# Rebuilding the three expert stages behind a selective-scan stack: layout, order of chunks, and who does which row-wise work

### Which function is being tuned?

```python
def _layernorm(x): ...                       # over the last axis, eps 1e-5; gamma, beta where given
x = x + _layernorm(mamba2(_layernorm(x)))    # x: (1, 8192, 512); two mamba blocks, plus the residual
x = x + _layernorm(soft_moe(_layernorm(x)))

def mamba2(x):                               # the residual of two blocks
    residual = x
    for i in range(2):
        x = _mamba_block(x, ...)             # scan over time, state 16, inner width 1024
    return x + residual

def soft_moe(x):                             # 16 experts x 16 slots = 256 slots
    xn = _layernorm(x) * gamma + beta
    x_unit = xn / max(|xn|, 1e-12)           # mu_unit: the same over axis 0 of mu
    logits = einsum('bnd,des->bnes', x_unit * scale, mu_unit)
    dispatch = softmax(logits, axis=1)       # over the 8192 rows
    combine = softmax(logits over all 256 slots)
    slot_in = einsum('bnd,bnes->besd', xn, dispatch)
    h = gelu(einsum('besd,edh->besh', slot_in, w1) + b1)
    slot_out = einsum('besh,ehd->besd', h, w2) + b2
    return einsum('besd,bnes->bnd', slot_out, combine)
```

### What does the change do?

- The last mamba layer's output is computed with time on partitions (the operands of its matmuls change places), so the logits stage no longer turns it. The input's row constant (`nmr`) is no longer added before a norm that would remove it, and the row constant of the first norm is added at the very end.
- The logits stage has no work on GpSimd in its chunks. VectorE scales and adds in one instruction; ScalarE writes `xh` and the logits; reciprocal square roots are Exp(-0.5 Ln). The order of steps in each engine's program spans five chunks. All loads and stores are issued by SyncE.
- In dispatch the denominators are summed on GpSimd and turned by 8 matmuls at the end; the exponentials of combine are taken here too; the weights are loaded in pieces between chunks; the experts' second layer alternates with the first.
- In combine VectorE reads the mix from PSUM, scales it and adds x1; ScalarE adds the constants and copies the turned exponentials. PSUM holds three halves of a chunk. The first four chunks of x1 are loaded during dispatch.
- The loops are written out.

```diff
-            parts(out, lambda b: (w_out[:, b, o * P:(o + 1) * P], zy[:, b, :]), part, NB)
+            if layer < LAYERS - 1:
+                parts(out, lambda b: (w_out[:, b, o * P:(o + 1) * P], zy[:, b, :]), part, NB)
+            else:
+
+                parts(out, lambda b: (zy[:, b, o * P:(o + 1) * P], w_out[:, b, :]), part, NB)
...
-
-def moe_logits(nc, ctx, d, rstd, nmr, logits, run_top):
-
+def pipelined(eng, depth, step):
...
-        sp.dma_start(mu[:], d["mu"]).then_inc(small_in, 16)
+        def load_x(c):
+            sp.dma_start(x[:, c % 3], d["x"][c].rearrange("j p d -> p j d")).then_inc(x_in[c % 3], 16)
+
+        def load_m(c):
+            sp.dma_start(m[:, c % 2], d["xt"][c + LAYERS * NC]).then_inc(m_in[c % 2], 16)
+
+        sp.dma_start(mu[:], d["mu"]).then_inc(mu_in, 16)
...
+        def step(i, s, live):
+            if live[0] and i + 2 < NC:
+                sp.wait_ge(r_set, i + 1)
+                load_m(i + 2)
+            if live[2]:
+                c = i - 2
+                sp.wait_ge(xh_set, c + 1)
+                sp.dma_start(d["xh"][c], xh[:, s]).then_inc(xh_stored[s], 16)
+            if live[1]:
+                c = i - 1
                 sp.wait_ge(x1_set, c + 1)
-                sp.dma_start(x[:, s], d["x"][bass.ds(c, 1)].rearrange("a j p d -> p (a j) d")).then_inc(x_in[s], 16)
-                sp.wait_ge(ta_set, c * J + 1)
-                sp.dma_start(mt[:], d["xt"][bass.ds(c + LAYERS * NC, 1)].rearrange("a p k t -> (a p) k t")).then_inc(mt_in, 16)
+                sp.dma_start(d["x1"][c], x1[:, 1 - s]).then_inc(x1_stored[1 - s], 16)
...
                 for j in range(J):
-                    dve.wait_ge(ta_set, i * J + (j + 2))
-                    dve.tensor_tensor(r[:, s, j, :], ta[:, j % 2, :], res[:, j, :], ALU.add).then_inc(r_set, 1)
...
+                    at = i * J + j
+                    ins = dve.scalar_tensor_tensor(r[:, s, j, :], x[:, i % 3, j, :], rstd[:, at:at + 1], m[:, s, j, :], ALU.mult, ALU.add)
+                ins.then_inc(r_set, 1)
...
+                dve.wait_ge(mv_set, c + 1)
+                dve.wait_ge(r1_set, c + 1)
+                dve.scalar_tensor_tensor(shift[:, c * J:c * J + J], mv[:, s1, :, 0], -1.0, r1[:, s1], ALU.mult, ALU.mult)
...
+                for j in range(J):
+                    ins = dve.scalar_tensor_tensor(x1[:, s1, j, :], r[:, s1, j, :], r1[:, s1, j:j + 1], x[:, c % 3, j, :], ALU.mult, ALU.add)
+                ins.then_inc(x1_set, 1)
...
-                ins = act.activation(res[:, j, :], x[:, s, j, :], ACT.Identity, scale=rstd[:, bass.ds(c * J + j, 1)],
-                                     bias=nmr[:, bass.ds(c * J + j, 1)])
...
+                for j in range(J):
+                    ins = act.activation(xh[:, s, j, :], x1[:, s, j, :], ACT.Identity, scale=r3[:, s, j:j + 1], bias=nb3[:, s, j:j + 1])
+                ins.then_inc(xh_set, 1)
...
+                act.activation(log1[:], mv[:, s, :, 1], ACT.Ln, bias=eps[:]).then_inc(log1_set, 1)
...
+                act.activation(r1[:, s], log1[:], ACT.Exp, scale=-0.5).then_inc(r1_set, 1)
...
+                for k in range(KD):
+                    act.wait_ge(tb_set, c * KD + k + 1)
+                    act.activation(xnt[:, s, k, :], tb[:, (c * KD + k) % 3, :], ACT.Identity, scale=gamma_t[:, k:k + 1],
+                                   bias=beta_t[:, k:k + 1]).then_inc(xnt_set, 1)
+                act.wait_ge(xnt_set, c * KD + KD)
+                if c > 0:
+                    act.wait_ge(ssq_set, c)
+                act.activation(xsq[:], xnt[:, s], ACT.Square).then_inc(xsq_set, 1)
...
+                act.activation(log3[:], norm_sq[:, c % 2], ACT.Ln).then_inc(log3_set, 1)
+                act.wait_ge(log3_set, c + 1)
+                act.activation(rs[:, c % 2], log3[:], ACT.Exp, scale=-0.5).then_inc(rs_set, 1)
+                act.wait_ge(rs_set, c + 1)
+                act.wait_ge(tl_set, c + 1)
+                for j in range(J):
+                    ins = act.activation(logits[:, c * J + j, :], tl[:, c % 2, j, :], ACT.Copy, scale=rs[:, c % 2, j:j + 1])
+                ins.then_inc(log_set, 1)
...
                 act.wait_ge(mv2_set, c + 1)
-                act.activation(sd2[:], mv2[:, :, 1], ACT.Sqrt, bias=eps[:]).then_inc(sd2_set, 1)
...
-                for j in range(J):
-                    ins = act.activation(r[:, s, j, :], r[:, s, j, :], ACT.Identity, scale=r1[:, j:j + 1], bias=nb1[:, j:j + 1])
-                ins.then_inc(rn_set, 1)
...
-                    act.activation(xnt[:, s1, k, :], tb[:, k % 2, :], ACT.Identity, scale=gamma_t[:, k:k + 1],
-                                   bias=beta_t[:, k:k + 1]).then_inc(xnt_set, 1)
...
         def step(i, s, live):
-            if live[0]:
-                pe.wait_ge(mt_in, i * 16 + 16)
-                for j in range(J):
-                    pe.wait_ge(r_set, i * J + (j + 1))
-                    for k in range(KD):
-                        mm = pe.transpose(ta[:, j % 2, k * P:(k + 1) * P], mt[:, k, j * P:(j + 1) * P], ident[:])
-                    mm.then_inc(ta_set, 1)
+            c = i - 2
             if live[2]:
-                c = i - 2
-                pe.wait_ge(xnt_set, c * KD + (KD + 2))
-                pe.wait_ge(log_set, c + 2)
+                pe.wait_ge(xh_set, c + 1)
+            for k in range(KD):
+                if live[2]:
+                    n = c * KD + k
+                    if n > 2:
+                        pe.wait_ge(xnt_set, n - 2)
+                    for j in range(J):
+                        mm = pe.transpose(tb[:, n % 3, j * P:(j + 1) * P], xh[:, s, j, k * P:(k + 1) * P], ident[:])
+                    mm.then_inc(tb_set, 1)
+                if live[3]:
+                    squares(c - 1, k)
+            if live[2]:
+                if c == 0:
+                    pe.wait_ge(mu_set, 1)
+                if c > 1:
+                    pe.wait_ge(log_set, c - 1)
+                pe.wait_ge(xnt_set, c * KD + KD)
                 for j in range(J):
                     for k in range(KD):
-                        mm = pe.matmul(tl[:, j, :], xnt[:, s, k, j * P:(j + 1) * P], mu[:, k, :], start=k == 0, stop=k == KD - 1)
+                        mm = pe.matmul(tl[:, s, j, :], xnt[:, s, k, j * P:(j + 1) * P], mu[:, k, :], start=k == 0, stop=k == KD - 1)
                 mm.then_inc(tl_set, 1)
-                pe.wait_ge(xsq_set, c + 1)
-                for j in range(J):
-                    for k in range(KD):
-                        mm = pe.matmul(ssq[:, j:j + 1], xsq[:, k, j * P:(j + 1) * P], ones[:, 0:1], start=k == 0, stop=k == KD - 1)
-                mm.then_inc(ssq_set, 1)
-            if live[1]:
-                c, s1 = i - 1, 1 - s
-                pe.wait_ge(xh_set, c + 3)
-                for k in range(KD):
-                    pe.wait_ge(xnt_set, c * KD + (k + 1))
-                    for j in range(J):
-                        mm = pe.transpose(tb[:, k % 2, j * P:(j + 1) * P], xh[:, s1, j, k * P:(k + 1) * P], ident[:])
-                    mm.then_inc(tb_set, 1)
-
...
+        for c in range(NC):
+            pool.wait_ge(e_added, c + 1)
+            pool.wait_ge(e_set, c + 1)
+            pool.tensor_tensor(e_sum[:], e_sum[:], e[:, c % 3], ALU.add).then_inc(e_added, 1)
...
-            i = 2 * pair
-            for s in range(2):
-                sp.wait_ge(summed, i + (s + 1))
-                sp.dma_start(xh[:, s], d["xh"][bass.ds(i + s, 1)].rearrange("a p j d -> (a p) j d")).then_inc(xh_in[s], 16)
+        for c in range(NC):
+            if c > 1:
+                sp.wait_ge(summed, c - 1)
+            sp.dma_start(xh[:, c % 2], d["xh"][c]).then_inc(xh_in[c % 2], 16)
+            if 2 <= c < 2 + KD:
+                sp.dma_start(w1[:, c - 2], d["w1"][:, c - 2]).then_inc(w1_in, 16)
+            if 6 <= c < 10:
+                q = slice((c - 6) * 4, (c - 6) * 4 + 4)
+                sp.dma_start(w2[:, q], d["w2"][:, q]).then_inc(w2_in, 16)
...
+            dve.tensor_tensor(e[:, c % 3], logits[:, c * J:c * J + J, :], top_rep[:].unsqueeze(1).to_broadcast([P, J, SLOTS]),
+                              ALU.subtract).then_inc(diff_set, 1)
+            if c > 1:
+                dve.wait_ge(row_set, c - 1)
+            dve.tensor_reduce(neg_row[:, c % 2], logits[:, c * J:c * J + J, :], AX_X, ALU.max, negate=True).then_inc(row_top, 1)
...
+        act.preload_act_table_set("natural_log_exp_and_others")
+        for c in range(NC):
+            act.wait_ge(diff_set, c + 1)
+            act.activation(e[:, c % 3], e[:, c % 3], ACT.Exp).then_inc(e_set, 1)
+
+            act.wait_ge(row_top, c + 1)
+            for j in range(J):
+                at = c * J + j
+                ins = act.activation(logits[:, at, :], logits[:, at, :], ACT.Exp, bias=neg_row[:, c % 2, j:j + 1],
+                                     accum_out=den_c[:, at:at + 1])
+            ins.then_inc(row_set, 1)
...
-                pe.wait_ge(xh_in[s], i * 8 + 16)
-                for j in range(J):
```

(151 more changed lines are left out.)

621 lines of the change are left out of this document (259 added, 362 removed).

### Where does the old version spend its time?

The page is one execution under the profiler, slowest core; times in us unless marked ns, Lnnn a source line. Parts: engine busy times, 40 slices in busy tenths (PEclk is TensorE's granted clock), DMA queues, the critical chain, the costliest instruction groups (busy, mean ns, idle before and its releaser), DMA issues. The chain is left out here.

```text
span 8068.7 us, 103428 instructions
## 1 busy us (share of the span) xinstructions
PE 7221.5 (89%) x31688; PEld 4128.2 (51%) x31688; DVE 7450.5 (92%) x8498; ACT 5928.7 (73%) x11165; POOL 6709.5 (83%) x2904
## 2 busy tenths in 40 slices
PE   7899999999999999999999999999999999877886
PEld 3555555555555555555555555555555555446752
DVE  3999999999999999999999999999999999976617
ACT  6787788878877877777777777777777777644415
POOL 4999999999999999999999999999999999962103
PEclk9999999999999999999999999999999999887889
DMA  2111111111121111211111111111111111115424
GB/s 84 59 65 65 66 60 65 58 61 57 61 65 65 65 66 60 66 55 58 63 53 53 54 55 55 54 50 54 54 54 47 53 53 54 49 39 199 188 84 156
DMA packets 230099, 549.39 MB, mean 68 GB/s; under 512 B 27024, under 2 KB 27280, under 8 KB 210768
## 3 DMA queue, kind: packets, MB, share of 16 engines
q1 hardware_dynamic: 196304, 458.25, 18.0%
q10 hardware_dynamic: 33280, 84.95, 2.7%
HBM read 441.39 MB, written 101.71 MB: 67 GB/s over the span
## 5 line engine op out<-in xcount | busy, mean ns | idle before, releaser
L1082 POOL TENSOR_TENSOR bu<-w,b_rep 128x1024 f32<-128x1024 f32 x2048 | 4807.3, 2365 | 541.8 <-DVE h L1162 531.3
L1162 DVE TENSOR_TENSOR_SCAN h<-decay,h_last,bu 128x512 f32<-128x512 f32 x3840 | 4814.1, 1274 | 14.0 <-ACT decay L853 14.0
L585 PEld LDWEIGHTS turn<-ident_m,h 128*128 128x128 f32 x16384 | 1948.2, 142 | 2707.8 <-DVE acc L1182 1325.0
L853 ACT ACTIVATE decay<-delta,neg_a 128x512 f32<-128x512 f32 x4096 | 2777.4, 690 | 648.2 <-DVE h L1162 609.6
L585 PE MATMUL turn<-ident_m,h 128*128 128x128 f32 x16384 | 2556.2, 280 | 425.4 <-DVE acc L1182 351.1
L1182 DVE SCALAR_TENSOR_TENSOR acc<-turn,c_now,acc 128x512 f32<-128x512 f32 x3072 | 2243.7, 730 | 71.9 <-ACT c_now L881 43.2
L869 ACT ACTIVATE prod<-turn,c_now 128x512 f32<-128x512 f32 x1024 | 701.0, 685 | 503.4 <-PE turn L585 367.9
L1097 POOL TENSOR_TENSOR prod<-prod 128x1024 f32<-128x1024 f32 x448 | 1057.8, 2361 | 10.6 <-ACT prod L869 10.6
L511 PE MATMUL proj<-x_conv,w_in 128*128 128x512 f32 x2048 | 1041.6, 600 | 4.2 <-ACT x_conv L843 1.0
L511 PE MATMUL proj<-zy,w_out 128*128 128x512 f32 x2048 | 1009.7, 597 | 24.0 <-ACT u L754 20.5
L511 PE MATMUL proj<-conv_in,conv_diag 128*128 128x512 f32 x2048 | 1024.8, 594 | 0.2 <-ACT halo L746 0.2
(11 more groups left out here) (170 smaller groups left out, 6058.5 us busy)
## 6 DMA issues: line engine op xcount, KB each, us to landing
b_rep<-b_rows SPq DMA_DIRECT2D x1024, 256.0 KB, 3.2
x_gate<-xt SPq DMA_DIRECT2D x32, 1024.0 KB, 7.0
xt<-stage ACTq DMA_DIRECT2D x128, 256.0 KB, 2.4
x_conv<-xt SPq DMA_DIRECT2D x31, 1024.0 KB, 6.9
x_gate<-in_x_dram SPq DMA_DIRECT2D x16, 1024.0 KB, 6.7
x_l<-in_x_dram SPq DMA_DIRECT2D x16, 1024.0 KB, 5.9
mt_l<-xt SPq DMA_DIRECT2D x16, 1024.0 KB, 5.7
x<-x_l ACTq DMA_DIRECT2D x16, 1024.0 KB, 6.3
```

The lines of the kernel that those rows point to most:

```text
L585: mm = pe.transpose(out[:, b * P:(b + 1) * P], h[:, (G * GROUPS + k) % H_RING, b, j * P:(j + 1) * P], ident[:])
L853: act.activation(decay[:, (G * SLOTS_BODY + s) % DEC_RING, :], delta[:, blk, :], ACT.Exp, scale=neg_a[:, n, blk:blk + 1]).then_inc(decay_s ...
L1082: pool.tensor_tensor(bu[:, (G * PAIRS + s // 2) % BU_RING, :, :], w[:, blk:blk + 2, :], b_rep[:, g % B_RING, :].unsqueeze(1).to_broadcast( ...
L1162: dve.tensor_tensor_scan(h[:, (G * GROUPS + k) % H_RING, b, :], decay[:, (G * SLOTS_BODY + s) % DEC_RING, :], bu[:, (G * PAIRS + s // 2) % ...
```

### What were the times without the change?

| | us |
|---|---|
| time, median of 3 runs | 8073.38 (8071.4 to 8074.62) |
| the profiled execution: own time / span | 8070.49 / 8068.7 |
| mamba stack, to the last output projection | 0 to about 7256 |
| logits stage, to the last max | about 7256 to 7638 |
| dispatch stage | 7638 to 7847 |
| combine stage | 7847 to 8069 |
| logits: first and last of the 16 adds on GpSimd (`x_l<-r_l,x_l`) | 7288.7, 7596.7 |
| dispatch: first and last of the 16 large exponentials (`e_d<-diff_d`) | 7646.5, 7777.8 |
| combine: table load for the square root in one chunk, and in the next | 7877.44, 7890.29 |
| 64 matmul instructions of the last output projection (`proj<-zy,w_out`), 512 columns, from 7225.52 | 29.66 |

### What was expected?

Each expert stage was taken as bound by its chunk's period: engines waiting in turn in logits and combine, TensorE full in dispatch. Savings 76 + 40 + 52 = 168 us take 8073 to 7905 us; range 7860 to 7955.

### Faster or slower?

The edit saved 2.5% of the run time.

The changed kernel takes 7866.08 us (7862.09 to 7870.07), the kernel before 8072.39 us in the same comparison: a ratio of 0.9745, 95% interval 0.9728 to 0.9762, 206 us less. The forecast was 7905 us. The mamba stack keeps its time: the last output chunk is copied out at 7255.2 us in both.

| stage | before | after | less | forecast less |
|---|---|---|---|---|
| logits (from 7256 to the last max) | 381.6 | 296.4 | 85.2 | 76 |
| dispatch | 209.5 | 174.8 | 34.8 | 40 |
| combine | 221.6 | 137.6 | 84.0 | 52 |
| sum | 812.7 | 608.7 | 204.0 | 168 |

A forecast was written before the change was run, and what follows sets the result against it.

The forecast's parts named there:

- The single copy of the mix in PSUM: Combine before: part of a 12.85 us ring a chunk, with table loads (2.6 us) and slow small VectorE steps.
- Combine, forecast 52 us less: Combine: TensorE's mix (8.3 us) and turns (1.15) bound a chunk; 9.6 us instead of 12.85, saving 52 us.
- Logits, forecast 76 us less: Logits stage: 3.5 us less a chunk, 56 us, plus about 20 us from a shorter start and end.
- the new ring: Logits chunk: turns with squares 6.8, `xnt` 0.77, square 1.9, logits before 2.0, small steps 1.3, `xh` 3.2; 17 with hand-overs.
- The first half: Logits stage: TensorE works 18 us of a 20.5 us chunk; 3.2 us of turns go, 14.8 us stay.
- Start and end of the logits stage, forecast 20 us less: Logits stage: about 20 us less from shorter start and end, since the norm of mu leaves the start.
- Dispatch, forecast 30 + 10: Dispatch: period 8.75 to 6.9 us without the denominators' instructions, saving 30 us; 10 us from overlapped experts at the end.
- The way to a slower time: Logits chunk's four 1 MB transfers serialize on one queue at 5.9 us each, 23.6 us a chunk: 8085 us; slower: 0.02.

### Why was the prediction right, and where its reasons were not?

**What made the kernel 206 us faster.** The three expert stages lost 85, 35 and 84 us. Before, in the two large ones, the engines handed each chunk round a ring with pauses, and TensorE was 82 per cent busy in the logits stage and 73 in combine; after, it is 93 and 100 per cent busy. Two causes are isolated in combine: in the kernel before, with the square root's function-table loads alone removed the kernel took 8040.7 us against 8071.1, with GpSimd's add of x1 alone left out 8040.9, with both 8015.0. So 56 of combine's 84 us are the table loads and GpSimd's add, about half each (the add was left out, where the changed kernel has it on VectorE). The other 28 belong to the rest of the rebuilt stage and are not taken apart. The single copy of the mix in PSUM, which the forecast named too, is among them: TensorE waited 52.3 us for it before, 14.7 with both causes removed, and 0.0 after.

**The size of the forecast.** 7866 us lies 6 us inside the fast end of the forecast range, 7860 to 7955. The forecast was 38 us short: by stages 32 in combine and 9 in the logits stage, with 5 too many in dispatch.

**Combine, forecast 52 us less, measured 84: the right bound, a wrong price.** The forecast said that TensorE's mix and turns would bound a chunk, and took 8.3 and 1.15 us for them from rows over a stretch in which the clock was partly at its lower level (0.93 of full speed in the mean), where a burst of eight matmul instructions took 3.7 us in some chunks and 5.4 in others. The chain after shows 6.87 and 0.90, 7.77 us a chunk at a granted clock of 1.00, against 9.6 forecast: 29 us over 16 chunks. The cheaper number stood in the front of the same document: 64 matmul instructions of that shape back to back in 29.66 us, which is 7.4 for 16. A price for a stage that will be full has to come from a stretch that was full.

**Logits, forecast 76 us less, measured 85: about the right size by a wrong step.** The forecast took 3.2 us of turns off a TensorE that works 18 us of a period of 20.5, and then added the new ring's terms to 17 us. (Its rows have the turns' 32.0 us in 9.5 chunks, 3.4 us each, and TensorE busy 163.26 of 200 us, 16.7 of 20.5; the 18 adds up groups that overlap.) The first half is refuted: with only the layout changed, so that these turns are gone, the kernel took 8055.7 us against 8071.1, 15 us less and not 50, and about 10 of the 15 are an earlier start of the first chunk. A second buffer for the logits on top gave about 6 more, GpSimd's add left out 20 more. That is 41 us out of 85 (from differences of separate comparisons, and with the add left out, where the changed kernel has it on VectorE). One further step, the root of the squares' sums moved ahead of a pass of ScalarE, cost 24 to 25 us without GpSimd's add and 5 to 6 with it: ScalarE's pass then stood behind TensorE's squares, a path of 21.0 us in one chunk without the add, at a mean period of 20.0.

**What the other half is.** The changed kernel has other work on each engine and another order at once: squares of the chunk before between the turns, `xnt` ahead of the root, scaling on ScalarE. No single piece in the old order gave it. One thing is shown from the other side: with the order of after kept, and TensorE made to wait until the logits of the chunk before are out, the kernel took 7903.5 us and not 7866.1. The buffer that was worth about 6 us in the old order is worth 37 in the new one, where TensorE's pauses for `xh` are 1.0 us a chunk in the mean, too little to hide a wait of 4.0 in. The exact share of each reordered step stays open.

**The new ring, forecast 17 us, measured 16.0: the right shape, one engine wrong.** The forecast named turns with squares, the last `xnt`, its square, the logits before, small steps and `xh`: TensorE to ScalarE to TensorE. The trace closes such a ring in 11 of 15 periods, but through VectorE. One chunk after (start us, us):

```profile
7413.84 8.82 PE L1538 MATMUL tl_l<-mu_l,xnt_l 128*128 128x256 f32 x32
7414.01 0.16 DVE L1405 TENSOR_SCALAR norm_sq_l<-ssq_l 128x4 f32<-128x4 f32 x1 [7.47 <-PE ssq_l L1512]
...
7414.09 1.23 DVE L1410 TENSOR_TENSOR run_top<-run_top,logits 128x1024 f32<-128x1024 f32 x1
7415.24 2.46 DVE L1254 BATCH_NORM_STATS2 stats_l<-x_l 128x6 f32<-128x512 f32 x4
...
7418.03 2.71 DVE L1376 SCALAR_TENSOR_TENSOR r_l<-x_l,rstd_x,m_l 128x512 f32<-128x512 f32 x4
...
7420.66 0.15 DVE L1383 SCALAR_TENSOR_TENSOR nb_l<-mv_l,r_l 128x4 f32<-128x4 f32 x1
...
7420.85 2.93 ACT L1444 ACTIVATE xh_l<-x_l,nb_l,r_l 128x512 f32<-128x512 f32 x4 [2.16 <-DVE nb_l L1383]
...
7423.83 0.66 PE L1526 MATMUL tb_l<-ident_k,xh_l 128*128 128x128 f32 x4 [1.17 <-ACT xh_l L1444]
```

VectorE waits for the squares, works 6.8 us on end, and only then gives ScalarE the small tile for `xh`; ScalarE, whose steps the forecast added up, had been waiting 2.2 us for it, and it waited for it in all 16 chunks. So where TensorE waits for `xh`, its turns begin 9.7 to 10.2 us behind the start of the logits matmuls, whether these took 7.1 or 9.6. Then turns and squares follow: 5.3 us at full speed, up to 10.0 at the lower level, which moves the period between 13.8 and 19.5. That the sum came within 1 us is in part luck: the steps named were not those that set it. No run changes VectorE's steps alone.

**Start and end of the logits stage, forecast 20 us less, measured 15.** The first logits matmul starts 15.2 us earlier (7297.8 against 7313.0); 9.6 of these came already with the layout alone, as the first load no longer waits behind the norm of mu. From the start of the last chunk's logits to the last max it is 15 us in both. The 15 periods between account for the other 70, forecast 56.

**Dispatch, forecast 30 + 10, measured 33 + 0 (and 1.7 at its start).** Without the denominators' instructions the sums take 114.4 us and not 147.4. The overlap of the experts' two layers at the end brought nothing: from the last sum to the slots' output it is 52.0 us in both kernels. The busy time and granted clock show why, before (first layer, then second):

```profile
7799.00:7827.00 28.00, 27.17 (x128) 27.18 (x128) 0.77 (x2) 0.00 (x0) 0.00 (x0) 0.51 0.00 1
7830.00:7846.00 16.00, 15.71 (x32) 6.63 (x32) 0.10 (x1) 0.10 (x1) 0.00 (x0) 0.89 0.00 0
```

and after, where both alternate:

```profile
7690.00:7717.00 27.00, 27.00 (x81) 18.73 (x80) 0.69 (x1) 2.19 (x8) 0.00 (x0) 0.50 0.00 0
```

In both, the first layer's matmuls of 16 columns ran at 0.5 of full speed, its lower level of 1.2 GHz. Apart, the second layer ran at 0.89, 652 ns an instruction; alternated, it runs at 0.50 as well, and its mean over all 32 instructions is 921 ns, its busy time 25.2 us and not 15.7. What the overlap took from the waits, this gave back: from the first layer's first matmul to the second's last, it was 46.0 us before, with a wait of 2.8 between the layers, and 48.1 after, without one.

**The way to a slower time** was that one queue would serve its transfers of 1 MB one after another, 23.6 us a chunk, for 8085 us (a figure that its printed terms do not give: 8073 and 50, less 17 in combine, is 8106). It did not come: from 7300 to 7500 us the logits stage moved 247 GB/s, all but 0.2 of 49.4 MB through SyncE's queue, at a period of 16 us. The four transfers of a chunk took 4.5, 4.9, 4.8 and 8.6 us from issue to landing (medians), 22.8 together, so they overlapped, and VectorE waited for a transfer 0.8 us in all.

**Function tables, and the hold by GpSimd.** Each load took 1283 ns in the trace, and taking two out of each chunk gave 30 us over 16 chunks, 1.9 us a chunk. The Trainium skill, page "ScalarE: Activation LUTs", section "What ACT_TABLE_LOAD costs", gives the same 1283 ns, and about 1380 ns of drain with it; the trace shows the load 0.02 us behind the instruction before it and the next activation right behind the load (load from 7981.06, 1.28 us long, root at 7982.35), so here no such drain was paid. A VectorE product of two SBUF tiles of two columns took 2.01 us and ended with GpSimd's add, and 0.16 without it. The Trainium skill, page "GPSIMD Engine Reference", section "Specifications", says that GpSimd's SBUF interfaces are shared with VectorE's instructions that have two SBUF inputs or run in a 2-port mode; by that rule, the trace agrees, and the reciprocal with one input, which took 0.17 us under the same add, agrees too.

### What carries over to other kernels?

A busy engine is not a bound: before taking its removed work off the time, ask which wait it would shorten, and try it alone; here more than 3 us a chunk of TensorE's work shortened the period by 0.5. Where an engine waits in a ring, look up what it waited for in several chunks before adding up the steps of the engine behind it: here the named engine had 2 us to spare and another set the time. When a ring is read from one chunk of a trace, the sum of its terms equals the period for every path that closes, so it proves nothing until one term is changed; this holds for the rings above that no run changed. Look for very small instructions with a large mean (two columns, 1450 ns): they mark a hold by another engine, and its price is found by leaving that engine's work out. Price a stage that will be full from a stretch that is full, and do not mix matmuls that run at the half clock into ones that ran at the full clock without looking at what the granted clock does then.

### What did the runs show of the hardware?

- A VectorE product of two SBUF tiles of two columns (161 ns alone, 1450 in the mean beside GpSimd's adds of 2.35 us), and a `tensor_scalar` on one tile of four columns (170 ns alone, 1818 in the mean beside adds of 4.5 us), ended in the chunks read together with the GpSimd `tensor_tensor` that ran when they started (7987.16 and 7987.15; 7475.97 and 7475.94). A reciprocal on two columns beside the same add took 0.17 us. Leaving GpSimd's add out gave 30 us in combine and 20 in the logits stage.
- TensorE's granted clock was 0.50 from 7690 to 7717 us with TensorE 100 per cent busy, over matmuls of 16 columns alternating with some of 512. It was 0.82 in the mean from 7300 to 7500 us at 93 per cent, and 1.00 from 7731 to 7853 us at 100 per cent, over matmuls of 512 columns and turns. A wait of 4.0 us put into each logits chunk was followed by turns and squares of 5.2 us (once 5.4), where without it they took 5.3 to 10.0, and cost 2.4 us a chunk.
